# Expert stage: selection masks by DMA instead of matmuls, causal mask on VectorE, and a later second mixer sequence

**Trace summary.** The page is one execution under the profiler, slowest core; times in us unless marked ns, Lnnn a source line. Parts: engine busy times, 40 slices in busy tenths (PEclk is TensorE's granted clock), DMA queues, the critical chain, the costliest instruction groups (busy, mean ns, idle before and its releaser), DMA issues.

```text
span 309.8 us, 5345 instructions; the slowest of 8 cores (302.2 to 309.8 us)
## 1 busy us (share of the span) xinstructions
PE 281.3 (91%) x2092; PEld 218.3 (70%) x2092; DVE 206.2 (67%) x456; ACT 126.6 (41%) x360; POOL 65.3 (21%) x77
## 2 busy tenths in 40 slices
PE   8778878997899999789999989899997989999996
PEld 6566665354775567779867659895674979767896
DVE  2749869506766653654877986579698855786563
ACT  2164363553187774004159521213872213366100
POOL 4303037930260010100001550100054110001000
PEclk9799996579799999799999999999999999999999
DMA  7993000000000000000000000000000000000000
GB/s 148 331 322 146 2 0 0 1 2 0 2 1 2 1 2 0 2 0 0 2 1 3 0 0 2 0 2 0 2 2 0 2 0 2 17 2 1 2 0 17
DMA packets 2249, 7.91 MB, mean 26 GB/s; under 512 B 176, under 2 KB 1328, under 8 KB 1968
## 3 DMA queue, kind: packets, MB, share of 16 engines
q1 hardware_dynamic: 2224, 7.57, 8.0%
HBM read 7.31 MB, written 0.26 MB: 24 GB/s over the span
## 4 chain that ended last, share of the span: by engine, by line
PE 67%; DVE 22%; issue 5%; ACT 4%; POOL 1%; DVEq 0%; ACTq 0%; POOLq 0%
PE bank L1180 17%; PE bank L190 6%; PE bank L1171 5%; DVE all_states L485 4%; PE bank L1123 4%; DVE mixer_vaug L1278 4%; PE bank L816 4%; PE bank L1154 3%; PE bank L1125 3%; PE bank L1124 3%; PE bank L800 3%; PE bank L1142 2%; PE bank L1108 2%; PE bank L1105 2%; DVE all_norm L182 1%
## 5 line engine op out<-in xcount | busy, mean ns | idle before, releaser
L1278 DVE COPY_PREDICATED mixer_vaug<-moe_onehot,bank 128x512 f32<-128x512 uint32 x64 | 45.4, 725 | 13.6 <-PE bank L1125 13.2
L1180 PE MATMUL bank<-all_pack_moe_o,all_turned_place 128*128 128x128 f32 x352 | 47.9, 281 | 0.0
L1180 PEld LDWEIGHTS bank<-all_pack_moe_o,all_turned_place 128*128 128x128 f32 x352 | 44.4, 197 | 0.0
L1220 ACT ACTIVATE mixer_probs<-bank,moe_minus_max 128x128 f32<-128x128 f32 x64 | 26.0, 415 | 32.1 <-DVE moe_minus_max L1284 32.1
L1308 DVE TENSOR_TENSOR all_turned_place<-bank,mixer_probs 128x512 f32<-128x512 f32 x44 | 29.6, 685 | 14.0 <-PE bank L1171 11.5
L190 PE MATMUL bank<-all_clock_rows 128*128 128x256 bf16 x246 | 37.4, 302 | 1.1 <-POOL all_clock_rows L238 1.1
L1123 PE MATMUL bank<-all_experts_high,moe_n_high 128*128 128x512 f32 x64 | 30.7, 480 | 3.8 <-DVE mixer_vaug L1278 3.8
L1171 PE MATMUL bank<-moe_picksT,moe_spread 128*128 128x256 f32 x128 | 29.9, 320 | 3.7 <-DVE all_turned_place L1308 2.1
L190 PEld LDWEIGHTS bank<-all_clock_rows 128*128 128x128 bf16 x246 | 24.5, 106 | 10.1 <-issue 4.2
L1229 ACT ACTIVATE all_turned_place<-bank,moe_top_gate 128x256 f32<-128x256 f32 x64 | 23.4, 420 | 11.4 <-PE bank L1142 11.2
L485 DVE TENSOR_TENSOR_SCAN all_states<-all_decay,all_states 128x256 f32<-128x256 f32 x32 | 27.5, 901 | 0.0
(11 more groups left out here) (218 smaller groups left out, 491.5 us busy)
## 6 DMA issues: line engine op xcount, KB each, us to landing
all_pack_moe_v<-in_moe_v SPq DMA_DIRECT2D x1, 2048.0 KB, 17.8
all_pack_moe_o<-in_moe_o SPq DMA_DIRECT2D x1, 2048.0 KB, 21.5
all_pack_mix_back<-in_mix_back SPq DMA_DIRECT2D x1, 640.0 KB, 9.7
all_pack_moe_front<-in_moe_front SPq DMA_DIRECT2D x1, 608.0 KB, 11.4
all_pack_mix_front<-in_mix_front SPq DMA_DIRECT2D x1, 581.5 KB, 7.9
all_pack_gla<-in_gla SPq DMA_DIRECT2D x1, 520.5 KB, 21.9
all_pack_ffn<-in_ffn SPq DMA_DIRECT2D x1, 355.0 KB, 6.1
all_x<-in_x SPq DMA_DIRECT2D x1, 256.0 KB, 3.6
```

The source lines that it names most:

```text
L1180: ins = pe.matmul(acc[:, t * C:(t + 1) * C], s.picked[g % 3][:, j, t * P:(t + 1) * P], w["moe_o"][:, p, e + j, :], start=(g == 0 and j == ...
L1220: ins = act.activation(s.probs[:, h, at], s_banks[h % 3][:, at], ACT.Exp, bias=s.minus_max[:, h, t:t + 1], accum_out=s.sums[:, t * EH + h: ...
L1278: dve.copy_predicated(s.values[:, t, :, :], s.onehot[:, t, :, e:e + 1].bitcast(U32).broadcast_to([P, EH, EK]), e_banks[j % 2][:, :].rearra ...
```

**Timings so far.**

| what | before |
|---|---|
| measured time, median of three | 312.07 us |
| the profiled execution: its time, span of its slowest core | 311.62 us, 309.8 us |
| busy in the span: PE, DVE, ACT, POOL | 281.3 (91%), 206.2 (67%), 126.6 (41%), 65.3 (21%) us |
| chain that ended last, by engine | PE 67%, DVE 22%, issue 5%, ACT 4% |
| keep_clock matmuls L190, PE | 246 instructions, 37.4 us busy |
| output matmuls L1180, PE | 512 instructions, 69.0 us busy |
| row maximum L1284, DVE, reading a bank | 64 instructions, 351 ns each |
| expert selection L1278, DVE | 64 instructions, 725 ns each |
| attention output to SBUF L1238, ACT | 8 instructions, 598 ns each |
| mask matmuls L1102 and L1103, PE | 64 instructions, 11.8 us busy |

**Task.**

```
x = x + 0.5 * ffn0(layernorm(x))
x = x + attn0(layernorm(x))        # a recurrence, then softmax attention, 16 heads of 8 (the "mixer")
x = x + 0.5 * ffn0(layernorm(x))
x = x + 0.5 * moe(x)
x = x + gla(x)                     # gated linear attention, a recurrence
x = x + 0.5 * moe(x)

def moe(x):                        # 8 heads of 64, 8 experts
    q, k = x @ w_q, x @ w_k
    gates = sigmoid(x @ w_gate)                   # [b, h, n, e]
    sel = argmax(gates, -1)
    gm = one_hot(sel) * gates
    values = einsum('bhne,ehdk,bnd->bhnk', gm, value_experts, x)
    attn = softmax(where(causal, q k^T * 64 ** -0.5, min))
    out = einsum('bhij,bhjk->bhik', attn, values)
    return einsum('bhne,ehkd,bhnk->bhnd', gm, output_experts, out).sum(heads)
```

**Patch.** The spread matmuls and the picks that fed them are gone. The one-hot selection is transposed, rounded to bf16 (it holds zeros and ones), stored in DRAM and loaded back, with each row broadcast to 64 partitions, as `masks` (eight transfers of 64 partitions x 4 KB per run). The gate divided by the softmax sum goes the same way as float32 `coefs` and scales the attention output, now on DVE instead of ACT. The two mask matmuls of each head are gone: a DVE tensor_tensor_reduce adds the mask, writes the negated scores to SBUF and takes the minimum, and the exponential reads SBUF. Most of B's attention moves from ahead of run 0 into run 0. Beyond the cut diff, keep_clock counts change: FFN of A 6 to 22, B's front 12 to 18, first scores of A 6 to 10, first expert front 12 to 20, end of A's mixer 7 to 2; some semaphores are merged.

```diff
 TURN, RUN = 36, 100
-B_FRONT_AT = {"tensor": (2, 4, 6, 9, 10, 10, 12, 25, 26, 28, 30, 40, 40), "scalar": (3, 4, 4, 4, 4, 28, 30, 32, 37, 40),
-              "vector": (1, 2, 7, 8) + (14,) * 7 + (36, 39, 41, 41)}
+B_FRONT_AT = {"tensor": (2, 4, 6, 9, 10, 10, 16, 25, 30, 32, 36, 43, 43), "scalar": (3, 4, 4, 4, 4, 30, 37, 38, 41, 43),
+              "vector": (1, 2, 7, 8) + (14,) * 5 + (37, 38, 39, 41, 43, 43)}
 SPLIT_AT = {"scalar": (2, 5, 5, 6, 6, 7, 7, 8, 8)}
...
 A_FRONT_AT = {"tensor": (41, 42, 43, 44), "scalar": (41, 42, 43, 44), "vector": (40, 41, 44, 44, 44)}
-B_ATTENTION_AT = {"tensor": (42, 42, 43, 43, 44, 44, 101, 102, 103, 104, 105, 106, 107, 108, 109, 110, 111, 112, 113, 114),
-                  "scalar": (42, 42, 43, 43, 44, 44, 101, 102, 103, 104, 105, 106, 107, 108, 109, 110, 114)}
+B_ATTENTION_AT = {"tensor": (44, 44, 101, 101, 103, 103, 105, 105, 107, 107, 109, 109, 110, 110, 111, 111, 112, 112, 113, 113),
+                  "scalar": (44, 44, 101, 102, 103, 104, 105, 106, 107, 108, 109, 109, 110, 110, 111, 111, 113)}
 END_AT = {"tensor": (115, 116, 117), "scalar": (116,), "vector": (115, 117)}
...
 NORM_BANKS, PROJ_BANKS, V_BANKS = (0, 2), (1, 3), ((5, 6, 5, 6), (4, 2, 4, 2))
-VALUE_BANKS, V_ROW_BANKS, QK_ROW_BANKS, TURN_BANKS = (7, 4), (0, 4), (7, 2), ((5, 6), (7, 0))
+VALUE_BANKS, V_ROW_BANKS, QK_ROW_BANKS, TURN_BANKS = (7, 4), (0, 4), (7, 5), ((5, 6), (7, 0))
 SCORE_BANKS, SUM_BANKS = ((5, 6, 7), (5, 6)), ((0, 1), (7,))
...
     pe.wait_ge(s.kv_done, of(n, D, D))
+    if n:
+        pe.wait_ge(s.exp_done, of(n, 0, H))
     for t in range(TILES):
...
     s.sums = s.sb("sums", [P, TILES * EH])
-    s.picks = s.sb("picks", [P, TILES, 2, EH * NE], F32R)
-    s.picksT = s.sb("picksT", [P, T], F32R)
-    s.spread = s.sb("spread", [P, PAIRS, NE, P], F32R)
+    s.masksT = s.sb("masksT", [EH * NE, T], BF16)
+    s.coefsT = s.sb("coefsT", [TILES * EH, P])
+    s.masks = s.sb("masks", [P, PAIRS, NE, T], BF16)
+    s.coefs = s.sb("coefs", [P, PAIRS, T])
+    s.masks_out = nc.dram_tensor("masks_out", (EH * NE, T), BF16, kind="Internal").ap()
+    s.coefs_out = nc.dram_tensor("coefs_out", (EH, T), F32, kind="Internal").ap()
     s.coef = s.sb("coef", [P, TILES * EH])
     return s
...
             if h >= 3:
-                pe.wait_ge(s.exp_done, of(r, h - 2, EH))
+                pe.wait_ge(s.max_done, of(r, h - 2, EH))
             elif r and h < 2:
-                pe.wait_ge(s.picked_ready, of(r, 0, SPREADS))
+                pe.wait_ge(s.probsT_ready, of(r, 0, EH))
             elif r:
...
                 pe.wait_ge(s.gate_exp_ready, 1)
-            bank = s_banks[h % 3]
-            pe.matmul(bank[:, 0:P], w["ident_bf"], w["mask_rows"], start=True, stop=True)
-            pe.matmul(bank[:, 2 * P:CAUSAL], w["ident_bf"], w["mask_rows"], start=False, stop=True, skip_group_check=True)
         for h in pair:
-            pe.matmul(s_banks[h % 3][:, 0:P], head(s.qT, h, 0, P), head(s.kT, h, 0, P), start=False, stop=True,
-                      skip_group_check=True)
+            pe.matmul(s_banks[h % 3][:, 0:P], head(s.qT, h, 0, P), head(s.kT, h, 0, P), start=True, stop=True)
         for h in pair:
-            pe.matmul(s_banks[h % 3][:, P:CAUSAL], head(s.qT, h, P, P), head(s.kT, h, 0, T), start=False, stop=True,
-                      skip_group_check=True).then_inc(s.rows_ready, 1)
+            pe.matmul(s_banks[h % 3][:, P:CAUSAL], head(s.qT, h, P, P), head(s.kT, h, 0, T), start=True,
+                      stop=True).then_inc(s.rows_ready, 1)
...
-    def turn_picks():
-
-        pe.wait_ge(s.picks_ready, r + 1)
+    def turn_masks():
+
+        pe.wait_ge(s.onehot_ready, r + 1)
+        if r:
+            pe.wait_ge(s.x_done, r)
         for t in range(TILES):
-            ins = pe.transpose(s_banks[2][:, t * P:(t + 1) * P], s.picks[:, t].rearrange("p s m -> p (s m)").bitcast(F32),
-                               w["ident"])
-        ins.then_inc(s.picks_turned, 1)
+            ins = pe.transpose(s_banks[2][0:EH * NE, t * P:(t + 1) * P], s.onehot[:, t].rearrange("p h e -> p (h e)"), w["ident"])
+        ins.then_inc(s.masks_turned, 1)
+
+    def turn_coefs():
+
+        pe.wait_ge(s.coef_ready, r + 1)
+        pe.wait_ge(s.exp_done, of(r, EH, EH))
+        pe.transpose(s_banks[2][0:TILES * EH, T:T + P], s.coef[:], w["ident"]).then_inc(s.coefs_turned, 1)
...
-    def spread(g):
-
+    def expert_outputs(g):
         if g == 0:
-            pe.wait_ge(s.picksT_ready, r + 1)
-        if g < 2:
-            pe.wait_ge(s.probsT_ready, of(r, EH - 1 + g, EH))
-        else:
-            pe.wait_ge(s.picked_ready, of(r, g - 1, SPREADS))
-        p, e = g // (NE // 2), 2 * (g % (NE // 2))
-        for j in range(2):
-            ins = pe.matmul(s_banks[g % 2][:, j * T:(j + 1) * T], s.spread[:, p, e + j, :], s.picksT[:], start=True, stop=True)
-        ins.then_inc(s.spread_ready, 1)
-
-    def expert_outputs(g):
-
+            pe.wait_ge(s.coefsT_ready, r + 1)
         pe.wait_ge(s.picked_ready, of(r, g + 1, SPREADS))
...
-    if r == 0:
-        pe.wait_ge(k.loaded["moe_masks"], 16)
     beside.until(AT_START)
     for p in range(PAIRS):
+        if p == 1:
+            pe.wait_ge(s.masksT_ready, r + 1)
         score_rows(p)
+        if p == 0:
+            turn_masks()
         for h in (2 * p, 2 * p + 1):
...
         expert_values(EH + h)
-        if h == PICKS_AT:
-            turn_picks()
+        if h == COEFS_AT:
+            turn_coefs()
         beside.until(AT_PROBS + h)
...
     for g in range(SPREADS):
-        if g + 2 < SPREADS:
-            spread(g + 2)
         expert_outputs(g)
...
             at = slice(t * P, t * T + P)
-            ins = act.activation(s.probs[:, h, at], s_banks[h % 3][:, at], ACT.Exp, bias=s.minus_max[:, h, t:t + 1],
+            ins = act.activation(s.probs[:, h, at], s.probs[:, h, at], ACT.Exp, scale=-1.0, bias=s.minus_max[:, h, t:t + 1],
                                  accum_out=s.sums[:, t * EH + h:t * EH + h + 1])
...
         ins.then_inc(s.probsT_ready, 1)
-        if h == PICKS_AT:
-            act.wait_ge(s.picks_turned, r + 1)
-            act.activation(s.picksT[:], s_banks[2][:, 0:T], ACT.Copy).then_inc(s.picksT_ready, 1)
+        if h == COEFS_AT:
+            act.wait_ge(s.coefs_turned, r + 1)
+            if r:
+                act.wait_ge(s.coefs_stored, 32 * r)
+            act.activation(s.coefsT[:], s_banks[2][0:TILES * EH, T:T + P], ACT.Copy).then_inc(s.coefsT_ready, 1)
         beside.until(AT_PROBS + h)
-    for b in range(2):
-        act.wait_ge(s.o_ready, of(r, b + 1, 2))
-        act.activation(s.oT[:, 2 * b:2 * b + 2, :].rearrange("p g t -> p (g t)"), e_banks[b][:, :], ACT.Copy).then_inc(s.oT_ready, 1)
     beside.until(AT_WEIGH)
...
         following.until(point)
-        if point == AT_PROBS:
-            weights()
+
+
+def moe_sync(sp, k, s, r):
+
+    sp.wait_ge(s.masksT_ready, r + 1)
+    if r:
+        sp.wait_ge(s.masks_loaded, 16 * EH * r)
+    sp.dma_start(s.masks_out, s.masksT[:]).then_inc(s.masks_stored, 16)
+    sp.wait_ge(s.masks_stored, 16 * (r + 1))
+    if r:
+        sp.wait_ge(s.picked_ready, of(r, 0, SPREADS))
+    for h in range(EH):
+        sp.dma_start(s.masks[EK * (h % 2):EK * (h % 2 + 1), h // 2].rearrange("p e t -> p (e t)"),
+                     s.masks_out[NE * h:NE * (h + 1)].rearrange("e t -> (e t)").unsqueeze(0).broadcast_to([EK, NE * T])
+                     ).then_inc(s.masks_loaded, 16)
+    sp.wait_ge(s.coefsT_ready, r + 1)
+    if r:
+        sp.wait_ge(s.coefs_loaded, 32 * r)
+    for t in range(TILES):
+        sp.dma_start(s.coefs_out[:, t * P:(t + 1) * P], s.coefsT[EH * t:EH * (t + 1)]).then_inc(s.coefs_stored, 16)
+    sp.wait_ge(s.coefs_stored, 32 * (r + 1))
+    if r:
+        sp.wait_ge(s.oT_ready, of(r, 0, 2))
+    for j in range(2):
+        sp.dma_start(s.coefs[EK * j:EK * (j + 1)],
+                     s.coefs_out.rearrange("(p j) t -> j p t", j=2)[j].unsqueeze(0).broadcast_to([EK, PAIRS, T])
+                     ).then_inc(s.coefs_loaded, 16)
...
     def largest(h):
+        if h == 0 and r == 0:
+            dve.wait_ge(k.loaded["moe_masks"], 16)
+            dve.wait_ge(k.mixer.pv_done, GROUPS)
+        elif h == 0:
+            dve.wait_ge(s.probs_turned, of(r, 0, EH))
         dve.wait_ge(s.rows_ready, of(r, h + 1, EH))
         for t in range(TILES):
-            ins = dve.tensor_reduce(s.minus_max[:, h, t:t + 1], s_banks[h % 3][:, t * P:t * T + P], AX_X, ALU.max, negate=True)
+            at = slice(t * P, t * T + P)
+            ins = dve.tensor_tensor_reduce(s.probs[:, h, at], s_banks[h % 3][:, at], k.w["mask_rows"][:, at], -1.0, -MASKED,
+                                           ALU.add, ALU.min, s.minus_max[:, h, t:t + 1])
         ins.then_inc(s.max_done, 1)
...
             dve.wait_ge(s.exp_done, of(r, EH, EH))
-            dve.reciprocal(s.coef[:], s.sums[:]).then_inc(s.coef_ready, 1)
+            chain.link(dve.reciprocal(s.coef[:], s.sums[:]))
```

(106 more changed lines are left out.)

**Forecast.** PE was taken to pace the expert stages, with DVE nearly as full beside gated attention. 312 - 15 + 5 + 3 + 1 - 1 = 305 us, and freed score banks made it 304 us, between 294 and 313.

**Outcome.** Run time went down by 3.5%.

The changed kernel takes 301.40 us (301.04 to 301.71, four runs) against 311.89 us (311.71 to 313.37, four runs). The ratio is 0.9653, 95% interval [0.9621, 0.9685]: 3.5% faster, a little more than the forecast 304 us.

The account below looks back on a forecast made before the run.

Parts of the forecast that it names:

- Moving the second sequence shifts work between phases: 1 us gained: Moving the second sequence into run 0 shifts work between a phase with filler matmuls and one without: 1 us gained.
- Removing the spreads saves 15 us of PE time, 10 of them kept: Expert output loops: 64 steps save 0.23 us each on PE, 15 us gross; 5 taken back for DVE in three runs.
- The mask matmuls bring nothing, since DVE limits the heads: Attention heads: mask matmuls leave PE but are credited with nothing, since DVE is busy 16.93 of 20 us.
- DVE's additions cost 3 us: DVE scales the attention output (8 products of about 0.69 us) and does a masked minimum writing scores: 3 us more.
- Late coefficients cost 0 to 1 us per run: Coefficients through DRAM: two transfers, about 7 us, mostly hidden by 4.7 us plus the weighing; 1 us exposed in all.

**Why the total came out and most of the reasons did not.**

**The main cause.** Most of the 10.5 us come from one reordering ahead of the four expert runs (0 to 3), not from the removed spread matmuls. PE no longer stands 2.4 us for sequence B's last spread of values, in front of sequence A's first attention scores. In the kernel before, the slowest core ran at 1.2 GHz from 50 to 60 us, behind that gap, and reached the first expert scores at 91.9 us, where a core that kept 2.4 GHz reached them at 84.9. In the changed kernel it is 82.0 us on the slowest core. With that one table entry alone (point 16 instead of 12) in the kernel before, it took 305.2 us instead of 312.0. With the gap filled by 18 matmuls on zeros and nothing started earlier it took 306.5 us, so about 5.6 us are the clock. With all the new tables for B and the new keep_clock counts, and the spread and mask matmuls left in, it took 304.4 us.

The Trainium skill, TensorE: Matmul & The Clock Gate, section HAM oscillation — how this bites in real kernels, describes this: a wait in which PE idles can make it fall to half clock, so that the next work starts cold. The traces agree, with 2.37 us idle followed by a granted clock of 0.50, but two cores with 7.13 and 7.12 us busy in the same stretch came out at 0.50 and 1.00, so here a gap makes the fall possible and not certain; why one core falls and another does not is open. The slowest of eight cores sets the time.

**"Moving the second sequence shifts work between phases: 1 us gained."** This step failed. The new tables and keep_clock counts alone measured 7.6 us (304.4 us). The prediction worked its 1 us out from no row. It looked at where the work goes and at the last run's chain of waits, not at the front of the slowest core, where the clock row of the page before already read 6, 5, 7 among its nines. The cores' spans, 302.2 to 309.8 us, said the same.

**"Removing the spreads saves 15 us of PE time, 10 of them kept."** Mis-sized. The rate of 0.23 us per step was right: the last run's loop fell from 17.5 to 14.6 us on a core that kept its clock. That is 2.9 us rather than 3.7, since three of the 16 pairs of spreads were issued ahead of the loop's first output matmul. In runs 1 and 2 the loop fell only from 23.8 to 23.1 us: busy PE fell from 22.7 to 20.4 us, idle PE rose from 1.1 to 2.7. In run 0 it fell from 25.2 to 23.5 on that core. So the four loops together gave 6.0 us, not 10. The loop in runs 1 and 2 also carries the end of the gated attention, the layer norm and the next front. Issuing that front later on PE changed the loop by 0.25 us and the kernel did not get faster (303.4 us): PE then stood 1.76 us for a product that DVE issued behind the layer norm, where it had stood 1.26 us for the norm. That points to the chain itself, which passes DVE, POOL, PE and ACT in turn, as what holds the loop; no run shortened it.

**"The mask matmuls bring nothing, since DVE limits the heads."** The size was nearly right: the heads of run 1 went from 15.4 to 15.0 us, those of run 3 from 11.0 to 10.1, with the score banks freed earlier as well. The reason was misread. The row with DVE busy 16.93 of 20 us is of 160 to 180 us, and the heads of that run end at 160.2; in them PE was busy 14.71 of 15.4 us and DVE 11.85.

**"DVE's additions cost 3 us."** Right in kind. The masked minimum takes 355 ns where the maximum took 351, plus a read of its accumulator of 85 ns, 64 times (5.5 us), and the scaling 8 times 681 ns. DVE's busy time rose by 6.8 us in all. How much of it lay on the path to the end, no run separates.

**"Late coefficients cost 0 to 1 us per run."** The store and the load were put at 7 us and took 6.6 on core 5, but what they cost the slowest core was put too low. In the last run, where nothing else runs beside it, the load landed after the weighing had ended and from weighing to first output took 4.0 us instead of 3.3 on one core, 5.0 on the slowest. There PE also fell to 1.2 GHz behind the wait, and the loop took 16.2 us instead of 14.6. Sending the coefficients two heads earlier gave 300.9 us, which can't be told from 301.4: the last run got shorter, but on the slower cores run 0 lost 3 us to the clock. In run 1, too, from weighing to first output took 5.0 us instead of 3.7, with a granted clock of 0.66, which the prediction did not have. The Trainium skill, DMA: Bandwidth & Descriptors, section Anatomy of one DMA, gives for transfers issued by GpSimd about 2.0 us and the bytes at 436 GB/s, an estimated 2.6 us for 256 KB; two such loads issued together by SyncE took 4.1 to 5.4 us each on the slowest core here, and the measurement decides.

**The two halves together.** With the masks and coefficients by DMA and the causal mask on DVE, but the old tables and keep_clock counts, the kernel took 307.7 us, 4.3 less than before, and saved 3.8 to 7.1 us in the expert runs. In the full change these runs keep 3.7 us on core 5 and nearly nothing on the slowest. The four further steps of B's attention in run 0 are the likely reason: run 0 takes 60.4 us on core 5, against 56.4 on the best core with the old tables, and ahead of it the same cores gain 3.6 us, the earlier start of A's attention included. The slowest core lost another 3.7 us: 1.1 in the loop of run 0, where its granted clock was 0.88 against 0.93, 1.0 to a coefficient load that landed later in run 3, 1.5 to the clock in the loop behind it. That the total came within 3 us is luck: two errors of opposite sign met. On the slowest core the forecast put 1 us ahead of the runs and 7 us into them, and it came to 9.9 and nearly nothing.

**What to carry to other kernels.**

Look at the slowest core's granted clock, stretch by stretch and beside a faster core, before costing any change: a gap of 2.4 us on PE cost it 7 us. An instruction issued in order ahead of another sequence's critical step makes that step wait for its inputs too; moving it behind was worth 6.8 us here, where the whole DMA and DVE half, with 128 spread matmuls fewer, was worth 4.3. A change that takes matmuls away and adds waits can cost clock as well: in four executions of the changed kernel every core had a mean granted clock of 0.970 to 0.983, where six of the eight cores of the profiled kernel before had 0.989 to 0.994. So the saving is to be checked on every core. Whether fewer matmuls do this without the new waits was not tried.

**What the hardware showed that was not expected.**

The same instructions with the same busy share (7.13 and 7.12 of 10 us) left one core at 1.2 GHz and another at 2.4. DVE's product took 692 ns in the median with a bf16 mask in SBUF, against 691 with float32 in a bank: reading bf16 from SBUF saved nothing, and single ones took up to 1212 ns. A store of two 4 KB pieces to DRAM was waited for 1.4 us in one trace and 3.4 us in another, with the coefficients sent earlier. The longer one was issued while the DMA engines still carried the mask loads (busy share 0.87 to 1.09), the shorter one after they had ended (0.05).
